# Expert tiles with the first layer's units in partitions, and the expert's first weights copied to a fixed place

### Which function is being tuned?

```python
h = _layernorm(x) * (1 + cb) + sb
route = softmax(h @ router_w + router_b); e = argmax(route)
a, g = split(h @ w1[e], 2)          # w1: 8 x 128 x 1024
y = (silu(a) * g) @ w2[e]           # w2: 8 x 512 x 128
x = x + gb * y * max(route)         # 4096 rows of 128, float32
```

### Which lines change?

The first layer is made with the weights as the stationary operand, one block of 128 units at a time: the result has units in partitions, which is what the second layer needs, and the transposes of gated units and their evacuation go. ScalarE copies the 128 x 1024 first weights of each tile's expert into one of two places whose address is fixed. The second layer of a tile follows the first layer of the next one directly (before, it stood a tile later), writes to bank 3 where it wrote to a part of bank 0, and VectorE copies its result out ahead of gating and not behind it.

```diff
-        GU, GUT = (S_[h]... for h in range(NHALF))
+        GU = S_[0]...
+        W1E = prod_o[...][:, 0:2 * F2].rearrange("p (r f) -> p r f", r=2)
...
             def hidden(g):
-                expert[g] = pe.value_load(tex[s][0:1, j:j + 1], min_val=0, max_val=E - 1)
+                pe.wait_ge(sem("w1_copied"), g + 1)
                 pe.wait_ge(sem("xst_ready"), g + 1)
                 for k in range(2):
                     if g >= 2:
                         pe.wait_ge(sem("silu_a") if k == 0 else sem("gu_ready"), g - 1)
-                    pe.matmul(bank[(1, 6)[g % 2] + k][:, :], XST[:, g % 2, :],
-                              W1[:, bass.ds(expert[g], 1), k * FF:(k + 1) * FF],
-                              start=True, stop=True).then_inc(sem("h_ps"), 1)
+                    for c in range(FC):
+                        f = (k * FC + c) * P
+                        m = pe.matmul(bank[(1, 6)[g % 2] + k][:, c * P:(c + 1) * P], W1E[:, g % 2, f:f + P], XST[:, g % 2, :],
+                                      start=True, stop=True)
+                    m.then_inc(sem("h_ps"), 1)
                     if k == 0 and g + 1 < G:
                         turn_x(g + 1)
-            def turn_g(g):
...
             def second(g):
+                expert = pe.value_load(tex[s][0:1, j:j + 1], min_val=0, max_val=E - 1)
+                pe.wait_ge(sem("gu_ready"), g + 1)
                 if g >= 1:
                     pe.wait_ge(sem("ys_ready"), g)
-                    m = pe.matmul(bank[0][:, P:P + D], GUT[:, g % 2, k * P:(k + 1) * P], W2[:, bass.ds(expert[g], 1), k, :],
+                    m = pe.matmul(bank[3][:, 0:D], GU[:, g % 2, c * P:(c + 1) * P], W2[:, bass.ds(expert, 1), c, :],
...
-            for g in range(G + 2):
+            for g in range(G + 1):
                 if g < G:
                     hidden(g)
-                if 0 <= g - 1 < G:
-                    turn_g(g - 1)
-                if g >= 2:
-                    second(g - 2)
+                if g >= 1:
+                    second(g - 1)
...
# ScalarE
+            def copy_w1(g):
...
+                if g >= 2:
+                    act.wait_ge(sem("h_ps"), 2 * (g - 1))
+                expert = act.value_load(tex[s][0:1, j:j + 1], min_val=0, max_val=E - 1)
+                act.activation(W1E[:, g % 2, :].unsqueeze(1), W1[:, bass.ds(expert, 1), :], ACT.Copy).then_inc(sem("w1_copied"), 1)
+            for g in range(2):
+                copy_w1(g)
+            for g in range(G):
+                silu(g)
+                if g + 2 < G:
+                    copy_w1(g + 2)
...
# VectorE, in tile g
+                if g >= 2:
+                    ys(g - 2)
                 if g < G:
                     gate_u(g)
-                if g >= 2:
-                    ys(g - 2)
```

More of the change, by code:

```diff
@@ L208, in adaln_block @@
         YS = flatq[1][:, 2 * P:2 * P + YR * D].rearrange("p (r d) -> p r d", r=YR)
-        GU, GUT = (S_[h][:, :, :, :].rearrange("p n v k -> p (n v k)").rearrange("p (r f) -> p r f", r=2) for h in range(NHALF))
+        GU = S_[0][:, :, :, :].rearrange("p n v k -> p (n v k)").rearrange("p (r f) -> p r f", r=2)
+        W1E = prod_o[:, :, :, :].rearrange("p r s f -> p (r s f)")[:, 0:2 * F2].rearrange("p (r f) -> p r f", r=2)
         GB = WOG
@@ L601, in _ @@
             G = NTIME * NF
-            expert = {}
             def turn_x(g):
@@ L607, in turn_x @@
                     pe.wait_ge(sem("xst_ready"), g)
-                if g >= 4:
-                    pe.wait_ge(sem("ys_ready"), g - 3)
                 pe.transpose(bank[0][:, 0:P], XS[:, g % XR, 0:D], ID[:, :]).then_inc(sem("xt_ps"), 1)
             def hidden(g):
-                s, j = divmod(g, NF)
-                if j == 0:
-                    pe.wait_ge(sem("tex_ready", s), 1)
-                expert[g] = pe.value_load(tex[s][0:1, j:j + 1], min_val=0, max_val=E - 1)
+                pe.wait_ge(sem("w1_copied"), g + 1)
                 pe.wait_ge(sem("xst_ready"), g + 1)
@@ L621, in hidden, with second @@
                         pe.wait_ge(sem("silu_a") if k == 0 else sem("gu_ready"), g - 1)
-                    pe.matmul(bank[(1, 6)[g % 2] + k][:, :], XST[:, g % 2, :],
-                              W1[:, bass.ds(expert[g], 1), k * FF:(k + 1) * FF],
-                              start=True, stop=True).then_inc(sem("h_ps"), 1)
+                    for c in range(FC):
[3 more added lines that the diff above has]
+                    m.then_inc(sem("h_ps"), 1)
                     if k == 0 and g + 1 < G:
                         turn_x(g + 1)
-            def turn_g(g):
+            def second(g):
+                s, j = divmod(g, NF)
+                if j == 0:
+                    pe.wait_ge(sem("tex_ready", s), 1)
+                expert = pe.value_load(tex[s][0:1, j:j + 1], min_val=0, max_val=E - 1)
                 pe.wait_ge(sem("gu_ready"), g + 1)
                 if g >= 1:
[L631 to L638, removed]
                     pe.wait_ge(sem("ys_ready"), g)
-                pe.wait_ge(sem("xst_ready"), min(g + 4, G))
-                for k in range(FC):
-                    m = pe.matmul(bank[0][:, P:P + D], GUT[:, g % 2, k * P:(k + 1) * P], W2[:, bass.ds(expert[g], 1), k, :],
-                                  start=(k == 0), stop=(k == FC - 1))
+                for c in range(FC):
+                    m = pe.matmul(bank[3][:, 0:D], GU[:, g % 2, c * P:(c + 1) * P], W2[:, bass.ds(expert, 1), c, :],
+                                  start=(c == 0), stop=(c == FC - 1))
                 m.then_inc(sem("y_ps"), 1)
             turn_x(0)
-            for g in range(G + 2):
+            for g in range(G + 1):
                 if g < G:
@@ L1030, in silu @@
                 if g >= 2:
-                    act.wait_ge(sem("gut_ps"), g - 1)
+                    act.wait_ge(sem("y_ps"), g - 1)
                 act.activation(GU[:, g % 2, :], bank[(1, 6)[g % 2]][:, :], ACT.Silu).then_inc(sem("silu_a"), 1)
-            def gut(g):
-                act.wait_ge(sem("gut_ps"), g + 1)
-                if g >= 2:
[L1037 to L1044, removed]
+            def copy_w1(g):
+                s, j = divmod(g, NF)
+                if g == 0:
+                    act.wait_ge(sem("w1_in"), 16)
+                if j == 0:
+                    act.wait_ge(sem("tex_ready", s), 1)
+                if g >= 2:
+                    act.wait_ge(sem("h_ps"), 2 * (g - 1))
[7 more added lines that the diff above has]
+                    copy_w1(g + 2)
                 if F_GATES < g <= F_GATES + 4:
@@ L1422, in ys @@
                     dve.wait_ge(sem(f"ys_out{g % YR}"), 16 * (g // YR))
-                dve.tensor_copy(YS[:, g % YR, :], bank[0][:, P:P + D]).then_inc(sem("ys_ready"), 1)
+                dve.tensor_copy(YS[:, g % YR, :], bank[3][:, 0:D]).then_inc(sem("ys_ready"), 1)
             def finish(s, q):
```

### What did one profiled run look like?

One profiled execution on the slowest core, in us unless ns is written; L12 is line 12 of the kernel. 1 busy time (PEld: TensorE's weight loads), 2 busy tenths in 40 slices (PEclk: granted clock), 3 DMA queues, 4 the chain that ended last, 5 costly groups with the idle time before them and its releaser, 6 DMA issues.

```text
span 603.1 us, 8198 instructions
## 1 busy us (share of the span) xinstructions
PE 397.2 (66%) x2179; PEld 307.3 (51%) x2179; DVE 476.1 (79%) x1266; ACT 231.9 (38%) x527; POOL 299.5 (50%) x401
## 2 busy tenths in 40 slices
PE   3837635454919276755464568608989999999990
PEld 2312105444918276755464557604657666665660
DVE  5859999999999999999999999763576633447633
ACT  2876947212232235345343222132243433333330
POOL 1134135769986855667597414770121277232231
PEclk9968865677778677877767757957999999999996
DMA  7338899600000006500040000015110013223105
GB/s 185 61 66 113 100 124 149 43 2 1 1 1 1 0 1 248 173 0 1 6 65 1 1 1 1 23 48 103 50 29 27 23 54 92 70 82 86 47 23 148
DMA packets 50027, 33.91 MB, mean 56 GB/s; under 512 B 10960, under 2 KB 46560, under 8 KB 49984
## 3 DMA queue, kind: packets, MB, share of 16 engines
q1 hardware_dynamic: 46976, 28.01, 24.2%
q0 software_dynamic: 3008, 5.40, 2.9%
HBM read 14.21 MB, written 10.26 MB: 41 GB/s over the span
## 4 chain that ended last, share of the span: by engine, by line
DVE 32%; issue 23%; POOL 20%; PE 15%; DMA 5%; ACT 4%; SPq 1%; POOLq 0%; DVEq 0%; ACTq 0%
POOL prod_o L246 9%; PE bank L622 6%; POOL placed_y L802 4%; DVE U L1230 4%; DVE S L1244 4%; POOL sorted_h L779 3%; POOL prod_o L251 3%; PE bank L460 3%; DVE X L1188 2%; DVE big L1186 2%; DVE XN L1102 2%; PE bank L642 2%; DVE p L1225 1%; DVE big L1167 1%; DVE K L1334 1%
## 5 line engine op out<-in xcount | busy, mean ns | idle before, releaser
L492 PE MATMUL bank<-prod_o,ID 128*128 128x128 f32 x512 | 86.3, 338 | 91.0 <-ACT K L947 69.6
L246 POOL TENSOR_TENSOR prod_o<-Q,S 128x256 f32<-128x256 f32 x120 | 96.2, 831 | 66.1 <-PE bank L496 57.7
L492 PEld LDWEIGHTS bank<-prod_o,ID 128*128 128x128 f32 x512 | 80.4, 247 | 92.5 <-issue 70.5
L802 POOL DMA_INDIRECT placed_y<-Q,place x46 | 45.2, 982 | 114.2 <-DVE Q L1423 111.4
L622 PE MATMUL bank<-big,Q 128*128 x184 | 95.6, 616 | 2.6 <-issue 1.7
L940 ACT ACTIVATE p<-S,GAM 128x64 f32<-128x64 f32 x126 | 49.2, 410 | 104.5 <-DVE S L1244 104.5
L508 PE MATMUL bank<-big,ID 128*128 128x128 f32 (+3 forms) x256 | 42.6, 342 | 33.0 <-POOL big L730 33.0
L1032 ACT ACTIVATE S<-bank 128x512 f32<-128x512 f32 x46 | 27.5, 598 | 84.5 <-PE bank L622 84.5
L508 PEld LDWEIGHTS bank<-big,ID 128*128 128x128 f32 x256 | 41.8, 232 | 34.8 <-POOL big L730 34.4
L1244 DVE TENSOR_REDUCE S<-p 128x64 f32<-128x320 f32 x126 | 55.5, 486 | 0.0
L1230 DVE TENSOR_REDUCE U<-p 128x32 f32<-128x288 f32 x128 | 52.0, 452 | 0.0
(11 more groups left out here) (205 smaller groups left out, 764.0 us busy)
## 6 DMA issues: line engine op xcount, KB each, us to landing
big<-in_L_ffn_w_dram SPq DMA_DIRECT2D x1, 4096.0 KB, 13.1
big<-big SPq DMA_DIRECT2D x16, 192.0 KB, 4.7
Q<-sorted_h SPq DMA_DIRECT2D x46, 64.5 KB, 1.9
sorted_h<-ZERO SPq DMA_DIRECT2D x2, 1472.0 KB, 17.2
X<-in_L_attn_x_dram SPq DMA_DIRECT2D x8, 256.0 KB, 4.4
big<-big SPq DMA_DIRECT2D x16, 128.0 KB, 4.7
X<-Q SPq DMA_DIRECT2D x32, 64.0 KB, 2.4
K<-placed_y SPq DMA_DIRECT2D x8, 256.0 KB, 3.1
```

Of the source, the lines that this page charges most:

```text
L246: engine.tensor_tensor(slot[:, 0:HD, m, :, :], q, s_, ALU.mult)
L492: pe.matmul(ps, ID[:, :], prod_o[:, k % 2, i, :], start=(i == 0), stop=False, skip_group_check=True)
L802: pool.indirect_dma_start(placed_y[g // NF], bass.IndirectOffsetOnAxis(ap=place[:, g:g + 1], axis=0), YS[:, g % YR, :], None).then_inc(sem ...
```

### How fast was the old version?

| what | value |
|---|---|
| profiled execution, its span | 605.32 us, 603.1 us |
| TensorE busy over the span | 397.2 us (66%) |
| VectorE, ScalarE, GpSimd busy | 476.1, 231.9, 299.5 us |
| first-layer products (L622) busy | 95.6 us in 184 instructions |
| transposes of gated units (L633) busy | 27.6 us in 184 |
| second-layer products (L642) busy | 49.5 us in 368 |
| TensorE busy of 30 us, from 440, 470, 500, 530 | 27.57, 28.57, 29.89, 28.28 us |
| granted TensorE clock there | 1.00 of full speed |

### What was predicted before the run?

TensorE was taken to set the pace in 46 expert tiles: 46 x 0.36, about 16.5 us, less 4 to 5 (bank), about 2 (scatter), 1 to 2 (side work), plus about 1 back, about 10 us gained: 594 us, 585 to 601.

### Faster or slower?

New time over old: 1.0146, so slower.

The changed kernel takes 613.86 us (median of 10 runs, 608.9 to 619.37); the kernel before, beside it, 604.53 us (600.72 to 606.86). The ratio is 1.0146, interval 1.0103 to 1.019: slower, where 594 us was forecast.

The account below looks back on a forecast made before the run.

Parts of the forecast that it names:

- some 6 to 8 us are lost again: Expert-tile loop: bank wait 4 to 5 us, second half's scatter about 2, side work 1 to 2, about 1 back.
- tiles with side work take 1 to 2 us more: Tiles with side work, above all VectorE's finishing of the first half, already exceed 3.16 us: 1 to 2 us of gain lost.
- The strongest rival that the prediction named: Bank wait or ScalarE's and TensorE's register loads cost 0.6 us a tile: loop 11 us longer, 615 us; chance of slower 0.06.
- well inside a tile: On ScalarE, a 128x1024 copy of 1.0 us replaces a 0.6 us copy of transposed units and fits within a tile.
- The work that leaves TensorE in an undisturbed tile: Transposes of gated units, 0.43 us, go and 0.07 comes back: 3.16 to about 2.80 us a tile.
- what the second layer's instructions had shown: Eight second-layer instructions take 0.90 us, 0.11 each; so sixteen take about 1.80 where four took about 1.73.
- The handover between the halves: Second half's rows scattered by GpSimd from 481.76, first tile turned at 505.67: 24 us don't shrink, about 2 us lost.
- The allowance for the single bank: Second layer's bank has one tile less of slack for VectorE's copy: 0.1 us a tile, 4 to 5 us.
- the shorter end: At the loop's end the pipeline is one step shorter: about 1 us back.

### Why was the prediction wrong?

The prediction said: TensorE's work per expert tile shrinks from 3.16 to about 2.80 us, 46 tiles make 16.5 us, some 6 to 8 us are lost again, so 594 us. The kernel took 613.86 us, 9.3 more than before.

**The main cause.** In the four tiles in which the second half's rows are turned and shifted, the changed order makes TensorE wait for VectorE, and TensorE's clock falls. Before, the second layer came a tile later and wrote to a place that VectorE had read out in the tile before. Now it follows at once and needs the last result read out in this same tile, and VectorE's order put that copy behind four shifts (1.37 us) of rows that TensorE had only just transposed. From tile 10 to tile 14 the loop took 41.34 us where it had taken 22.98, a loss of 18.4 us, twice the loss of the whole kernel; other tiles gained. With nothing but that copy moved ahead of the shifts the kernel took 600.25 us in place of 613.86, and the four tiles 28.79. So 12.6 of the 18.4 us are shown to come from the place of that copy; the rest went with the first of the two further waits below.

**How 1.87 us of waiting became 4.2 us a tile.** The granted clock (as a share of full speed) was 0.66 on average from 448 to 486 us in the changed kernel and 1.00 from 448 to 471 us before. The average hides how the work itself ran: after 456.5 us it was 1.00 from 457.0 to 459.5, where TensorE worked 0.63 us and waited for the rest, and 0.50 from 460.0 to 466.5, where it worked all the time. Eight products of the first layer took 1.91 us in place of 1.06. With the same order, but with TensorE transposing an identity during the wait, the granted clock was 1.00 for three of these tiles and each took 6.64 us; with the copy moved, 5.34 at the same clock; in the changed kernel 9.57. So 2.93 us a tile are the clock, and 1.30 what the order costs at the full clock. The Trainium skill, "TensorE: Matmul & The Clock Gate", section "What's actually happening", says that "the default state is throttled, and activity releases the throttle"; the runs agree, in that the added transposes alone took the clock from 0.66 to 1.00.

**The step that failed: "tiles with side work take 1 to 2 us more".** This term was priced without following the order in which the engines go through such a tile. The 3.16 us tile was read from an undisturbed stretch, and the shorter distance between second layer and copy was priced from there, at 0.1 us a tile for all. In place of 1 to 2 us these tiles lost 18.4 us (tiles 11 to 14) and 5.8 us (tiles 15 to 21), against the kernel before. The strongest rival that the prediction named, 0.6 us a tile for the bank wait or for register loads everywhere, had the right bank and the wrong place, and no clock: undisturbed tiles became faster. That its 615 us lies near the measured 613.86 is luck.

**Two further waits of the same kind, both behind the new copy on ScalarE.** The copy of weights (1.06 us) can start only when the first layer of the same tile is done, and what stood behind it on ScalarE came later. The square root for the second half's norm: TensorE stood idle for 2.52 us before the second half's first transposes, and just after this the clock fell; in a kernel that already had the copy of the result and the gate rows moved ahead, moving the root ahead of the copy of weights too made this wait 0.43 us, the clock stayed at 1.00, the four tiles took 22.65 us, and the time fell from 596.45 to 589.07 us. The evacuation of gate rows: TensorE waited 1.04 us; with the copy of the result moved ahead, moving this evacuation ahead of the copy of weights too had brought the time from 600.25 to 596.45, and tiles 15 to 21 to 28.0 us, where the kernel before had 29.84 and the changed one 35.65. The prediction weighed the copy's length against the tile's length and found room ("well inside a tile"). That is true of ScalarE's time, and says nothing of what is queued behind the copy.

**What was right.** The work that leaves TensorE in an undisturbed tile is as large as forecast. With two banks for the result, undisturbed tiles took 2.79 us; the sum had 2.80. So the first layer in eight 128-column products with a weight load each costs what the second layer's instructions had shown, and the rival explanation, that the new form is slow in itself, falls for these tiles. The handover between the halves was there too, once the loop was fast: with all these waits moved (copy of the result, gate rows and square root ahead, two banks) the first scatter of the second half began at 475.29 us and its first tile was transposed at 498.50, 23.2 us later, tile 23 coming 4.42 us after tile 22 and not 3.00.

**What was mis-sized.** The allowance for the single bank was 0.1 us a tile and was 0.21 (3.00 against 2.79). The 3.16 us of the tile before were the short end: ten undisturbed tiles of the kernel before took 32.00 us. And with all waits moved the kernel took 582.28 us, 22 below the kernel before, where the sum had 16.5 before its deductions. Between the profiled runs it is 23.0 us: 16.2 are the loop (170.86 to 154.66 us from the first to the last row transpose), 3.0 what comes after the last of them (the sum had about 1 for the shorter end), and 3.8 an earlier start of the loop, which lay anywhere from 403 to 410 us in the kernels profiled. Inside the loop the gain lies elsewhere than the sum had it: 7.9 us from tile 35 to tile 45, in which the first half is finished (35.82 before, 27.90 with all waits moved), where it had 3.6 less the 1 to 2 for side work, and only 0.3 us in tiles 11 to 14. In tiles 36 to 39 of the kernel before the trace shows TensorE idle for 0.31 to 0.46 us ahead of the first layer and names no engine for it; what held them stays open.

**How it could have been read ahead of time.** TensorE's busy share over the span was 66% before, 65% in the slower kernel and 66% (380.8 of 580.1 us) in the fastest. The Trainium skill, "Perfetto Trace Analysis", section "Identifying the Most-Contended Engine", says that this share is no good measure of how close a kernel is to its limit; the three shares agree. The section "Optimization Strategy" of the Trainium skill's page "Perfetto Trace Analysis" would have one look for gaps on the engine and for what ends them; here the gaps of 1.87 us came with the change and were not yet there to be found. VectorE's order could have been read from the trace of the kernel before: it shifted for 1.36 us from 465.37 on and copied the result only at 467.25. Set beside the new need of the second layer for that copy in the same tile, these two rows would have shown the wait ahead of any run.

### What carries over to other kernels?

When a change makes a pipeline one step shorter, walk through every kind of iteration, those with side work first, and ask for each wait where the instruction that ends it stands in its own engine's order. A new instruction that fits into an engine's free time still delays everything queued behind it, by its wait as well as by its length. Put the short copy that frees a buffer ahead of longer work that must itself wait for the engine which needs the buffer.

### What did the runs show that was not expected?

Transposes whose result nobody reads made tiles faster: three tiles with 16 of them each took 6.64 us in place of 9.57, at clock 1.00. The whole kernel took 609.88 us in place of 613.86, with overlapping ranges, because the first filling came late.

The clock fell late. In the changed kernel it fell at 446.3 us, 0.4 us after a wait of 2.52 us had ended, came back at 456.5 us and fell again at 460.0, 0.8 us after the end of a wait of 1.87 us. At the first of these places a wait of 1.22 us in the kernel before, and waits of 0.43 and 1.03 us with the square root and the copies moved, left it at 1.00. The length of one wait does not decide it: the fall at 500.9 us followed a wait of 1.09 us, shorter than the 1.22 us that the clock outlasted.
